# Relation sums of the last graph layer: dense count matrices replaced by gathers over sorted edges with one-hot sums, seven relations folded ahead, and GpSimd's small transfers two under way at most

**Profile.** The page is one execution under the profiler, slowest core; times in us unless marked ns, Lnnn a source line. Parts: engine busy times, 40 slices in busy tenths (PEclk is TensorE's granted clock), DMA queues, the critical chain, the costliest instruction groups (busy, mean ns, idle before and its releaser), DMA issues.

```text
span 3698.9 us, 55829 instructions
## 1 busy us (share of the span) xinstructions
PE 3462.3 (94%) x22823; PEld 2642.5 (71%) x22823; DVE 2038.9 (55%) x4393; ACT 939.7 (25%) x1365; POOL 1363.0 (37%) x1094
## 2 busy tenths in 40 slices
PE   5898868999999999989989979899999999999998
PEld 4566556899899899934434478677777777777798
DVE  7877656432433454364443367777676544444477
ACT  0112313111211312222222266342222122222134
POOL 3767625566455567757777211300000000000021
PEclk8999989999999999989999989999999999999999
DMA  8789785543643455544554355543432422222233
GB/s 286 197 258 280 252 288 145 158 123 82 180 120 95 138 179 163 165 146 158 167 165 137 113 220 186 175 178 108 147 128 74 143 78 82 71 82 72 70 109 107
DMA packets 268704, 557.27 MB, mean 151 GB/s; under 512 B 94954, under 2 KB 118143, under 8 KB 266430
## 3 DMA queue, kind: packets, MB, share of 16 engines
q1 hardware_dynamic: 124504, 384.00, 29.6%
q10 hardware_dynamic: 64520, 116.89, 8.9%
q0 software_dynamic: 79424, 52.83, 8.8%
HBM read 370.13 MB, written 183.44 MB: 150 GB/s over the span
## 4 chain that ended last, share of the span: by engine, by line
PE 70%; DVE 11%; DMA 7%; POOL 6%; issue 4%; ACT 2%; SPq 1%; ACTq 0%; POOLq 0%; DVEq 0%
PE ps L442 50%; PE ps L825 11%; DMA EM<-ee,adr 2%; POOL EM L2483 2%; PE ps L447 2%; POOL gl L2493 2%; POOL gr L2493 2%; DVE eqj L989 2%; DVE eqj L986 2%; DMA slab<-T 1%; PE ps L710 1%; PE ps L712 1%; PE ps L711 1%; PE ps L491 1%; PE ps L492 1%
## 5 line engine op out<-in xcount | busy, mean ns | idle before, releaser
L442 PE MATMUL ps<-a,yy 128*128 128x384 f16 (+5 forms) x3200 | 429.2, 296 | 10.4 <-DVE yy L1685 9.0
L442 PE MATMUL ps<-wb,xh 128*128 128x256 f16 (+1 forms) x2560 | 427.7, 274 | 8.3 <-DVE xl L1257 5.4
L825 PE MATMUL ps<-mh,whl 128*128 128x384 f16 (+5 forms) x2048 | 426.3, 301 | 8.3 <-DVE ml L1832 7.5
L2444 POOL DMA_INDIRECT TR<-cnt,adr x167 | 277.2, 1660 | 362.0 <-DMA TR<-cnt,adr 345.7
L2533 POOL TENSOR_TENSOR graw<-graw,rsb 128x1280 f32<-128x1280 f32 (+1 forms) x2 | 5.7, 2854 | 1098.7 <-DMA graw<-GD 1098.7
L442 PEld LDWEIGHTS ps<-a,yy 128*128 128x128 f16 (+1 forms) x3200 | 311.6, 98 | 127.2 <-DVE yy L1685 9.3
L442 PE MATMUL ps<-wb,xl 128*128 128x256 f16 (+1 forms) x1280 | 350.2, 274 | 0.0
L710 PE MATMUL ps<-sl,x 128*128 128x512 f16 (+1 forms) x800 | 308.0, 385 | 29.8 <-ACT ue L2165 23.0
L2444 POOL DMA_INDIRECT T<-cnt,adr x167 | 271.9, 1628 | 133.6 <-DMA T<-cnt,adr 78.3
L711 PE MATMUL ps<-sl,x 128*128 128x512 f16 (+1 forms) x800 | 307.6, 384 | 0.0
L712 PE MATMUL ps<-sl,x 128*128 128x512 f16 (+1 forms) x800 | 307.4, 384 | 0.0
(11 more groups left out here) (355 smaller groups left out, 6913.1 us busy)
## 6 DMA issues: line engine op xcount, KB each, us to landing
TR<-zero_w SPq DMA_DIRECT2D x80, 625.0 KB, 4.7
EM<-neg ACTq DMA_DIRECT2D x40, 625.0 KB, 3.5
wraw<-in_L_gnn_weight SPq DMA_DIRECT2D x48, 512.0 KB, 3.3
UD<-ue ACTq DMA_DIRECT2D x90, 256.0 KB, 3.1
uu<-UD SPq DMA_DIRECT2D x45, 512.0 KB, 6.2
ar<-TR SPq DMA_DIRECT2D x72, 320.0 KB
eb<-EM SPq DMA_DIRECT2D x9, 2500.0 KB, 10.1
ar<-TR SPq DMA_DIRECT2D x72, 305.0 KB
```

The source lines that it names most:

```text
L442: i = pe.matmul(ap, l, r, start=(q == 0), stop=(q == len(pairs) - 1))
L825: ins = pe.matmul(ps[:, 0:cn], l, r, start=(q == 0), stop=(q == len(pairs) - 1))
L2444: return pool.indirect_dma_start(out=flat, out_offset=bass.IndirectOffsetOnAxis(ap=adr[:, n, t:t + 1], axis=0), in_=cnt[:, n, t:t + 1], in ...
```

**Old kernel.**

| | us |
|---|---|
| median of 3 runs (lowest to highest) | 3701.98 (3700.95 to 3704.1) |
| span of the profiled execution | 3698.9 |
| PE busy | 3462.3 (94%) |
| DVE busy | 2038.9 (55%) |
| POOL busy | 1363.0 (37%) |
| ACT busy | 939.7 (25%) |
| mean granted TensorE clock | 0.970 |

**Reference program.**

```python
def _rgcn(x, edge_index, edge_type, weight, root, bias):     # weight: 8 x 1024 x 1024
    msgs = x[src]
    out = x @ root + bias
    for r in range(8):
        mask = (edge_type == r)
        sums = segment_sum(msgs * mask[:, None], dst, num_segments=n)
        cnt = segment_sum(mask, dst, num_segments=n)
        out = out + (sums / maximum(cnt, 1.0)[:, None]) @ weight[r]
    return out
u = _rgcn(x, ...)
z = concatenate([u, x], axis=1) @ w_gate + b_gate            # w_gate: 2048 x 1024
h = tanh(u) * z + x * (1.0 - z)
x = layernorm(x + h)
```

**Patch.** In the changed kernel the table TR, its zeros, its scatter-adds, the comparisons of its keys, the folded products of root and gate with W_up, and every product with a count matrix are gone. Relation sums are made as follows.

1. The count of each cell (destination, relation) comes from one-hot matmuls (`counts`, 12 calls between the projections), its reciprocal goes to a table CT of 128 x 80 in DRAM. POOL fetches it per edge (`share`, 167 gathers of 128 numbers), then `times` (167), then writes for every edge a record of 16 bytes (row of YD, column, reciprocal) to its place in a list PT that is sorted by destination tile (`put_record`, 167 scatters). In all three at most two transfers are under way. The places are worked out on DVE during the first SAGE layer (`edge_places`). The list has 51 groups of 4 tiles of 128 edges: 204 tiles.
2. Seven relations are folded (NBR = 7: 112 folds, 14 groups of u products). Relation 7, root and the gate's x half are "late units": halves of 512 columns of x3·W, u = 0 to 5, ten tiles each, 24 matmuls per tile.
3. After z3, `build(r)` for r = 0 to 6; DVE adds u, ACT scales by the row's 1/sigma and writes the row to YD in DRAM (8 x 1250 rows of 1024 float32). Late units 0, 1, 2 follow builds 3, 4, 5; three tiles of unit 3 stand ahead of the sums, the 27 other tile-units behind the groups of the sums (`BESIDE`). The late units' weights are asked for by SP half a relation ahead of their use (`load_late`, four buffers).
4. Sums: POOL gathers 204 times 128 rows of YD (4 KB each) into six buffers; ACT multiplies by the reciprocal and rounds to float16 (`high_gathered`), DVE makes the low part (`low_gathered`), PE multiplies by a one-hot matrix `hot` (made by POOL beforehand, kept in DRAM) and sums each group of four tiles in two PSUM banks, and DVE adds them at a place of `sums` that it reads from memory (`add_sums`).
5. The gate in row form: u turned (8 transposes per tile), 48 fp32r matmuls of 512 columns per tile, mixing, layernorm, output, tile by tile.

```diff
-NBR = 5
+NBR = 7
...
+GROUPS, GT = 51, 4
+TILES = GROUPS * GT
+NGB, NUB, NYB, NOH, NZX, NLW = 6, 5, 3, 4, 3, 4
+LATE_SET = (0, 0, 0, 0, 1, 0)
+AHEAD = 3
+for n in range(AHEAD, 30):
+    BESIDE[44 * (n - AHEAD) // 27].append((3 + n // NT, n % NT))
...
             for n in range(20):
                 project(n)
-                for ts, _ in [g for _, g in zip(range(3), more)]:
-                    equal_keys(1, ts, 5 if n < 12 else 4)
+                if 3 <= n < 15:
+                    counts(n - 3)
...
+            def late_unit(u, i):
+                for k in range(8):
+                    t = ls[LATE_SET[u]][k]
+                    w.wait_ge(*V("late", 8 * u + k))
+                    pe.matmul(ps[0:r, :], x3t[:, k, 0, c], t[:, 0, :], start=(k == 0), stop=False)
+                    pe.matmul(ps[0:r, :], x3t[:, k, 0, c], t[:, 1, :], start=False, stop=False)
+                    ins = pe.matmul(ps[0:r, :], x3t[:, k, 1, c], t[:, 0, :], start=False, stop=(k == 7))
...
+            for g in range(GROUPS):
+                w.wait_ge(*oh_in[g % NOH](g))
+                for m in range(GT):
+                    t = GT * g + m
+                    w.wait_ge(*V("yl", t))
+                    for h in range(2):
+                        for j in range(2):
+                            ins = pe.matmul(psum.at("sums", g, j)[:, :], hot[g % NOH][:, m, :],
+                                            yp[t % NGB][:, h, 512 * j:512 * j + 512], start=(m == 0 and h == 0),
+                                            stop=(m == GT - 1 and h == 1))
+                for u, i in BESIDE[g]:
+                    late_unit(u, i)
...
+            def low_gathered(t):
+                dve.scalar_tensor_tensor(out=yp[a][:, 1, :], in0=yg[a][:, :], scalar=recs[:, t, 2:3], in1=yp[a][:, 0, :],
+                                         op0=ALU.mult, op1=ALU.subtract).then_inc(*V.tick("yl", t))
+            def add_sums(g):
+                first = dve.value_load(turns[0:1, g:g + 1], min_val=0, max_val=D * (NT - 1))
+                for j in range(2):
+                    to = sums[j][:, bass.ds(first, 512)]
+                    dve.scalar_tensor_tensor(out=to, in0=psum.at("sums", g, j)[:, :], scalar=yscale[:, 0:1], in1=to,
+                                             op0=ALU.mult, op1=ALU.add).then_inc(*psum.taken_out(V, "sums", g, j))
...
+            def share(t):
+                if t >= 2:
+                    w.wait_ge(*ct_in[t % 2](t - 2))
+                pool.indirect_dma_start(
...
+            def put_record(t):
+                if t >= 2:
+                    w.wait_ge(*pt_put[t % 2](t - 2))
...
             def times(t):
                 w.wait_ge(*bd_out("bd"))
+                if t >= 2:
+                    w.wait_ge(*cg_in[t % 2](t - 2))
...
             for t in range(ET):
-                w.wait_ge(*tr_add.now())
-                w.wait_ge(*V("adr", 1, min(t // 34 * 34 + 33, ET - 1)))
-                add_counts(TR, 1, t, RPAD * N - 1).then_inc(*tr_add.tick("last"))
-                for c in range(*(max(0, u - 20) + min(max(0, u - 60), 20) for u in (t, t + 1))):
-                    if c < ET:
-                        times(c)
+                share(t)
+            for t in range(ET):
+                times(t)
+            for t in range(ET):
+                put_record(t)
...
+            for t in range(TILES):
+                a = t % NGB
+                if t >= NGB:
+                    w.wait_ge(*V("yl", t - NGB))
+                pool.indirect_dma_start(
+                    out=yg[a][:, :], out_offset=None, in_=YD, in_offset=bass.IndirectOffsetOnAxis(ap=recs_i[:, t, 0:1], axis=0),
+                    bounds_check=NREL * N - 1, oob_is_err=False).then_inc(*rows_y[a].tick(t))
```

More of the change, by code:

```diff
@@ L470, in degrees, with counts @@
                 i.then_inc(*P.tick("degs", c))
+            def counts(c):
+                if c == 0:
+                    psum.take("ct", b=3)
+                    w.wait_ge(*psum.empty("ct"))
+                w.wait_ge(*V("cells", c))
+                for m, t in enumerate(COUNTED[c]):
+                    i = pe.matmul(psum.at("ct")[:, 0:80], cell_a[:, m, :], cell_b[:, m, :], start=(t == 0), stop=(t == ET - 1))
+                i.then_inc(*P.tick("ct", c))
             def project(n):
@@ L631, in tensor @@
                                   stop=True).then_inc(*P.tick("bsc"))
+                    if layer == 0 and q == 1:
+                        ps = psum.take("place")
+                        w.wait_ge(*V("rtot"))
+                        w.wait_ge(*psum.empty("place"))
+                        pe.matmul(ps[:, 0:NT], above[:, :], rtot[:, :], start=True, stop=True)
+                        pe.matmul(ps[:, 16:16 + NT], onesf[:, 0:1].broadcast_to([128, 128]), rtot[:, :], start=True,
+                                  stop=True).then_inc(*P.tick("place"))
                     if layer == 0 and q == 2:
@@ L811, in weigh @@
[L811 to L826 removed]
+            ps = psum.take("smx")
@@ new lines, in turn_x3 @@
+            def turn_x3(i):
+                w.wait_ge(*A("x3", i))
+                turn_rows("x3T", i, z3[i])
+            build(0)
+            ps = psum.take("sc")
+            w.wait_ge(*V("scale"))
+            w.wait_ge(*psum.empty("sc"))
+            pe.matmul(ps[:, 0:3], smx[0:3, NREL:].broadcast_to([3, 128]), ident[0:3, 0:3], start=True,
+                      stop=True).then_inc(*P.tick("sc"))
+            build(1)
+            for i in range(5):
+                turn_x3(i)
+            build(2)
@@ L926, in rsqrt @@
+            turn_u(0)
+            for i in range(NT):
+                if i + 1 < NT:
+                    turn_u(i + 1)
+                gate(i)
         def rsqrt(dve, w, y, v, t, *key):
@@ L1065, in vector @@
                 project(n)
-                for ts, whole in [g for _, g in zip(range(3), more)]:
-                    equal_keys(1, ts, whole)
+                if 2 <= n < 14:
+                    cell_hot(n - 2)
+                if n == 15:
+                    one_over_counts()
                 if n == 10:
@@ L1869, in vector @@
-            for i0, i1 in ((5, 10),):
-                for i in range(i0, i1):
-                    statistics(i, (1,))
-                put_out(i0, i1)
+                    dve.scalar_tensor_tensor(out=on[i % 3][0:r, c], in0=xr[i % 3][0:r, c], scalar=2.0, in1=z[0:r, c],
+                                             op0=ALU.mult, op1=ALU.add).then_inc(*V.tick("on", i))
+                    w.wait_ge(*V.now())
+                    dve.bn_stats(stb[0:r, i, j, :], on[i % 3][0:r, c]).then_inc(*V.tick())
@@ L1874, in scalar @@
+                aggregate(i, 2)
+                rstd(dve, w, "rs4", i, i + 1)
+            low_u(0)
+            for i in range(NT):
+                if i + 1 < NT:
+                    low_u(i + 1)
+                mix(i)
         def scalar(act):
@@ new lines, in scalar, with high_u, tanh_u @@
+            for s in zx_out:
+                s.at["last",] = s.n
+            def high_u(i):
+                r = ROWS[i]
+                for h in range(2):
+                    w.wait_ge(*P("uT", i, h))
+                    if i >= 2:
+                        w.wait_ge(*P("zg", i - 2, 1))
+                    copy(uT[i % 2][:, 0, 4 * h:4 * h + 4, 0:r], four(psum.at("uT", i, h), r), "uT", i, h)
+            def tanh_u(i):
+                r = ROWS[i]
+                w.wait_ge(*V("u"))
+                if i >= 2:
+                    w.wait_ge(*V("mixed", i - 2))
+                act.activation(th[i % 2][0:r, :], sums[0][0:r, D * i:D * i + D], ACT.Tanh).then_inc(*A.tick("tanh", i))
@@ new lines, in load_rows @@
+            def load_rows(i):
+                a, r = i % 3, ROWS[i]
+                if i >= 3:
+                    w.wait_ge(*V("on", i - 3))
+                sp.dma_start(xr[a][0:r, :], X3[128 * i:128 * i + r, :]).then_inc(*xr_in[a].tick(i))
+                w.wait_ge(*V("late", 63))
+                sp.dma_start(zr[a][0:r, :], ZX[128 * i:128 * i + r, :]).then_inc(*zx_in[a].tick(i))
+            for s in zx_out:
+                w.wait_ge(*s("last"))
+            for i in range(3):
+                load_rows(i)
@@ L2940, in sync @@
+            for i in range(NT):
+                if i + 3 < NT:
+                    load_rows(i + 3)
+                w.wait_ge(*A("outn", i))
+                sp.dma_start(out[128 * i:128 * i + ROWS[i], :], on[i % 3][0:ROWS[i], :]).then_inc(*out_put[i % 3].tick(i))
             for s in signals:
```

1637 lines of the change are left out of this document (716 added, 921 removed).

**Effect.** The kernel now needs 11.5% less time.

The changed kernel takes 3276.9 us (median; 3274.2 to 3291.0, four runs) against 3701.5 before: 0.8855 of it, 95% interval 0.8834 to 0.8877. The forecast was 3270. So the total was right to 7 us, and the first thing to ask is whether the steps were.

What follows compares the result with a forecast made beforehand. PE was taken to bound the kernel from 1306 us on, until another engine takes over. 3698.9 - 12 (early) - 46 (to z3) - 374 (z3 to end) = 3267, with 3 around it 3270 us; range 3170 to 3400.

Steps and rivals of the forecast that it cites:

- I take -12 us: Stretch up to 1306 us: shorter projection loop and unloaded slab transfers together save 12 us, bounds -25 and +15.
- about 1.4 with the wait: GpSimd's 501 small transfers, two under way: about 1.4 us each, 701 us in all, ending at 1081.
- Rival 2: Small transfers before the logits overrun: 2.05 us each, ending at 1407, 110 late, all on the path: 3380 us; chance 0.13.
- Rival 5: Small transfers: the limit of two never binds, since issues of 1.3 us are as slow as landings; nothing in the sum moves.
- Where the gain is cut off: 1294 us to z3: POOL's logits transfers end with PE's folded products, so the gain is 58 with the 12, not 268.
- DVE sets it, 2.1 us a tile: Relation sums, 204 tiles: DVE is the bound, 430 us with the ramp; bounds 365 and 540.
- The gaps of 0.1 us per instruction: Relation sums: gaps of about 0.1 us per DVE instruction, with the ramp, take DVE's 381 us to 430.
- 9.5/6 = 1.6: Relation sums: a buffer's round trip of 9.5 us over six buffers gives 1.6 us a tile, 323 us.
- my price for the case that the cover is gone: Late slabs in the builds: without cover, a landing of 6.2 us for each four slabs, 12 us a unit.
- rival 1: Relation sums: gathered rows come at the software queue's 162 GB/s, 537 us, 107 over the forecast: 3377 us; chance 0.17.
- rival 3: Relation sums: POOL and DVE exclude each other at each issue, 2.5 us a tile, 80 over: 3350 us; chance 0.06.
- 0.38 us an issue: Relation sums: waiting on the shared port, 0.38 us added to each POOL issue, would leave POOL under DVE's 2.1.

Runs made afterwards that it cites:

- the experiment: Four small transfers under way instead of two, through four shared semaphores, against the changed kernel (3276.9 us): 3228.3 us, 0.8725 of the kernel before.
- what the run shows: Late slabs asked for with none ahead, instead of two to four tiles or half a relation sooner, against the changed kernel: 3388.9 us, 112 more.

**Why the prediction was right, and where it was not.**

- **Stage by stage.** The total was right and so was the direction: from z3's end to the end 1372 us became 944. The reading behind it (PE is the bound from 1306 us on, so what is taken from it counts until another engine takes over) held. That the number came within 7 us was luck: its largest misses, +65 and -41, point in opposite directions.
- **Up to 1306 us.** The step "I take -12 us" failed: 1 us was gained. The loop's last matmul starts at 429.2, near the 429 computed for its end, but the 9 us that I gave to unloaded slab transfers were not there: the layer's products start at 455.2 instead of 452.1, and PE waits 22.9 us for DVE's matrix parts as it did before (21.1), with landings of 6.1 instead of 6.6 us.
- **The small transfers.** The term "about 1.4 with the wait" was the wrong one: with two under way 1.92 us. Half a median landing is 1.3 us, but GpSimd waits for them in order and pays for the slow ones, so the mean is what counts. With one under way it is 3.28 us at a median of 2.5, and from 400 to 750 us, beside the first layers' loads, the chain has landings of up to 7.7 us. Rival 2, which I gave 0.13, came about, and by the sign that I had named for it (logits starting after 1310; they start at 1360.3): 63 us behind the forecast's 1297, of its 110, 51 of which the limit costs, by the experiment. Its condition, over 1.83 us each, was met, and the adds into T and TR of the kernel before (median 3.8 us to landing, up to 10.5) were a warning. Rival 5 (the limit never binds) is wrong by the same runs.
- **"Where the gain is cut off".** Right, and shown: a third of the products' matmuls less does not move z3. The logits take 759 us, forecast 768. From their last landing to z3 it takes 177 us instead of the 164 forecast (24 + 139.7): the load of EM that the chain goes through lands at 2155.3, 36 us behind them and not 24, the rest follows in 141.7. Together: 63 late at the start, 9 less for the logits, 3 less for a slip in the sum (1297 + 768 is 2065, not 2068) and 14 more behind them, 65.
- **z3 to the sums.** 439.5 us for 453; builds 3 to 5 with their late units 79.8 each for 82, the first three in 164.0 with z3 for 168. That DMA bounds them is right only in part: 13 to 16 us for 11.2 MB, and nothing clear for 3 MB.
- **"DVE sets it, 2.1 us a tile".** The step that failed second: 1.91 us a tile, and DVE is not the sole bound. The gaps of 0.1 us per instruction were too many (DVE is busy for 345 us and its register reads take 26, of 401); the read of a place in memory, 0.5 us by my choice, costs half a microsecond on DVE's queue (the load of the register, and the operations behind it, 0.19 and 0.02):

```profile
L1735 DVEq TENSOR_LOAD <-turns x51: 299/304/554, 2755.8 to 3133.6; - x51
L1735 DVEq FUSED_REGOPS  x51: 190/190/216, 2756.4 to 3134.0; - x51
```

  How much of it hides behind the operation before was not tried. The latency term, "9.5/6 = 1.6", was too small: the landing in it was right (6.1 us for 6.2), but an issue is 1.30 us in the mean, and the waits of one queue for the other were left out. Pace times buffers is 10.3 us with five, 11.5 with six and 12.7 with seven, so it is no fixed round trip either.
- **The late slabs.** Costed at nothing, rightly so here, but my price for the case that the cover is gone was less than half of what the run shows.
- **The gate.** 138 us for 140.

The software queue's pace (rival 1) was 265 GB/s, not 162. GpSimd and DVE shutting each other out (rival 3) is there and small: with DVE's two-input operations on most of the time, gathers' issues have a median of 1.005 us and a mean of 1.295, against 0.962 and 1.045 for the logits' gl, and the longest is 3.44. The Trainium skill ("SBUF — State Buffer", section "Who interferes with whom") has the loser wait for a whole instruction; that agrees with single issues of 2.1 us (at 3003.9 and 3017.9 us of the changed kernel) while DVE works operations of 1.28 without a pause. The same section takes it, as inferred, that making the descriptors of a transfer needs the write interface, which an operation with two inputs leaves free; by that these issues would not be longer, and here they are, by 0.3 us in the mean. The prediction allowed 0.38 us an issue, without a working. GpSimd's 1.30 + 0.3 stays under the 1.91 of the stage. That it is this port is argued from the durations, not shown by a run.

**What to carry to other kernels.**

A limit on transfers under way cost more than half a median landing for each transfer here: 1.84 to 2.09 us with two under way, at a mean of 3.28 with one and a median of 2.5. Take the mean, and from a stretch with the same other traffic; where what waits for the last of them is on the path, multiply it out. When a stage is fed through a ring of buffers and an engine works near its share, neither need set the pace alone: move each by one to see the slope, and first see how far the stage varies in runs that leave it alone. A total that comes out right is no proof of its terms: here +65 and -56 stood side by side, and 49 us of the first were won back by one edit.

**What the runs showed that I had not expected.**

- Between four and six small transfers under way nothing changes in the time, and the finish (1106 and 1069 us) lies 200 us and more before the logits start; but at one under way a transfer costs 3.28 us, at two 1.84 to 2.09, at four 1.35 to 1.49.
- Slabs asked for too late made a tile of the build take 8.4 us, where PE needs 2.8 and a landing is 5.4, since they stopped the tiles' own work on the same engine.
- A stage with a DMA share of 1.02 at 386 GB/s in its middle did not clearly shorten when 3 MB were taken out of it, while 11.2 MB gave 13 to 16 us; ACT's wait for written rows stayed in the first case (28 us) and went in the second (1).
